# A quarter of GpSimd's residual add handed to VectorE, the reciprocal deviations copied to a fixed buffer, and two ScalarE jobs swapped, in a fused triangle-mix and expert kernel

### Which function is being tuned?

```python
xn = layer_norm(ln(x), norm_a, norm_b)
left = (xn @ Wl + bl) * sigmoid(xn @ Wlg + blg)
right = (xn @ Wr + br) * sigmoid(xn @ Wrg + brg)
out_gate = sigmoid(xn @ Wog + bog)
out = einsum('bkjd,bkid->bijd', left, right) / n
x = x + (layer_norm(out, on_a, on_b) * out_gate) @ Wo + bo
...
t = tokens(x)
logits = einsum('bsd,ed->bse', ln(t), gate_w) + gate_b
vals, idx = top_k(softmax(logits, axis=tokens), 8)
# gather the picked tokens, pool, two expert layers with gelu, scatter-add onto t
```

### What was edited?

All parts are in stage 3. (1) A new GpSimd copy, `columns`, puts the 8 reciprocal deviations per partition of step s+1 from a place that a loop register gives into `rcol`, a buffer of two fixed places; VectorE's `residual` and ScalarE's `scale_rest` take their scalar from there. (2) GpSimd's `residual_rest` adds 384 of the 512 words of the second half; VectorE adds the other 128 in a new `add_rest`, at the end of its step. (3) ScalarE's `normalise` (step s-1) goes ahead of `copy_transposed` (step s-2).

```diff
+WHOLE = 1
...
+        rcol = sb("rcol", [P, 2, 2 * TILES])
...
                 sp.wait_ge(s_ra, mark(1, s, 1))
+                sp.wait_ge(s_da, mark(1, s, 1))
                 settle(sp, s_tick_sp)
...
+            def columns(i, b):
+                s = 2 * i + b
+                pool.wait_ge(s_r3, mark(1, s - 2, 1))
+                pool.wait_ge(s_zr, mark(1, s - 2, 1))
+                nc.gpsimd.tensor_copy(rcol[:, b], rstd_tok[:, bass.ds(s * 2 * TILES, 2 * TILES)]).then_inc(s_rc, 1)
...
-                half = late_arena[:, 1, b, 1]
-                nc.gpsimd.tensor_tensor(half, half, wv[:, 2, b, 1], ALU.add).then_inc(s_ra, 1)
+                rest = late_arena[:, 1, b, 1, WHOLE * P:]
+                nc.gpsimd.tensor_tensor(rest, rest, wv[:, 2, b, 1, WHOLE * P:], ALU.add).then_inc(s_ra, 1)
...
                     if in_range(i, b, 1, STEPS):
+                        columns(*shifted(i, b, 1))
                         gate(*shifted(i, b, 1))
...
+            pool.wait_ge(s_rtc, NT * NT)
+            columns(0, 0)
             gate(0, 0)
...
             def scale_rest(i, b):
                 s = 2 * i + b
+                act.wait_ge(s_rc, mark(1, s, 1))
...
-                                                scale=rstd_tok[:, bass.ds(s * 2 * TILES + TILES + c, 1)])
+                                                scale=rcol[:, b, TILES + c:TILES + c + 1])
...
+                    if in_range(i, b, -1, STEPS):
+                        normalise(*shifted(i, b, -1))
                     if in_range(i, b, -2, STEPS):
                         copy_transposed(*shifted(i, b, -2))
-                    if in_range(i, b, -1, STEPS):
-                        normalise(*shifted(i, b, -1))
...
             def residual(i, b):
                 s = 2 * i + b
+                dve.wait_ge(s_rc, mark(1, s, 1))
...
-                                                          scalar=rstd_tok[:, bass.ds(s * 2 * TILES + c, 1)], in1=xs[:, b, 0, c],
+                                                          scalar=rcol[:, b, c:c + 1], in1=xs[:, b, 0, c],
...
+            def add_rest(i, b):
+                dve.wait_ge(s_zr, mark(1, 2 * i + b, 1))
+                some = late_arena[:, 1, b, 1, 0:WHOLE * P]
+                nc.vector.tensor_tensor(some, some, wv[:, 2, b, 1, 0:WHOLE * P], ALU.add).then_inc(s_da, 1)
...
+                if h:
+                    dve.wait_ge(s_da, mark(1, 2 * i + b, 1))
                 settle(dve, s_tick_dve)
...
                     if in_range(i, b, -3, STEPS):
                         best_values(*shifted(i, b, -3))
                         best_places(*shifted(i, b, -3))
-
-            dve.wait_ge(s_rtc, NT * NT)
+                    if in_range(i, b, 0, STEPS):
+                        add_rest(i, b)
+
             weighted(0, 0)
             pairs(dve, STEPS, stage3, drain=2)
```

More of the change, by code:

```diff
@@ L392, in build @@
         s_sin = [sem(f"s_sin{r}") for r in range(4)]
+        s_rc = sem("s_rc")
         s_c3 = sem("s_c3")
@@ L399, in build @@
         s_ra = sem("s_ra")
+        s_da = sem("s_da")
         s_v3 = sem("s_v3")
@@ L976, in _ @@
             for s_, n in ((s_bn, 1), (s_var, 1), (s_xhat, 1), (s_prod, 4), (s_acc, 1),
-                          (s_w3, 2), (s_r3, 1), (s_v3, 1), (s_m3, 2)):
+                          (s_w3, 2), (s_r3, 1), (s_da, 1), (s_v3, 1), (s_m3, 2)):
                 dve.sem_inc(s_, 2 * n)
-            for s_, n in ((s_lo2, 2), (s_rstd, 1), (s_xhp, 1), (s_lo, 2), (s_g3, 2), (s_ra, 1), (s_n3, 1), (s_k3, 1), (s_q3, 1)):
+            for s_, n in ((s_lo2, 2), (s_rstd, 1), (s_xhp, 1), (s_lo, 2), (s_rc, 1), (s_g3, 2), (s_ra, 1), (s_n3, 1), (s_k3, 1), (s_q3, 1)):
                 dve.sem_inc(s_, 2 * n)
```

### What does the profiler show before the change?

The page is one execution under the profiler, slowest core; times in us unless marked ns, Lnnn a source line. Parts: engine busy times, 40 slices in busy tenths (PEclk is TensorE's granted clock), DMA queues, the critical chain, the costliest instruction groups (busy, mean ns, idle before and its releaser), DMA issues. The chain is left out here.

```text
span 2807.4 us, 65542 instructions
## 1 busy us (share of the span) xinstructions
PE 2573.8 (92%) x15002; PEld 2097.7 (75%) x15074; DVE 2354.1 (84%) x4558; ACT 2279.8 (81%) x4430; POOL 1827.9 (65%) x1791
## 2 busy tenths in 40 slices
PE   7999999999999999899999999678898888988945
PEld 5888888888888888799999999656666666666623
DVE  6777777777777777699999999978888888888872
ACT  6888888888888888788888888768898888998940
POOL 7888888888888888200000000179999999999951
PEclk9999999999999999999999999889999999999977
DMA  5777777777777777899999999689999999999997
GB/s 194 269 269 269 269 269 269 269 269 269 269 269 270 269 270 263 321 346 351 344 353 348 349 344 353 244 308 361 357 366 354 359 354 358 365 362 360 363 343 251
DMA packets 280205, 872.96 MB, mean 311 GB/s; under 512 B 28286, under 2 KB 80656, under 8 KB 280176
## 3 DMA queue, kind: packets, MB, share of 16 engines
q1 hardware_dynamic: 276640, 871.37, 85.8%
q10 hardware_dynamic: 2896, 0.70, 0.1%
q0 software_dynamic: 640, 0.54, 0.1%
HBM read 492.97 MB, written 379.52 MB: 311 GB/s over the span
## 5 line engine op out<-in xcount | busy, mean ns | idle before, releaser
L1326 PE MATMUL banks<-x_parts,w_parts 128*128 128x512 f32 x4320 | 1067.8, 399 | 3.4 <-POOL x_parts L638 3.4
L1326 PEld LDWEIGHTS banks<-x_parts,w_parts 128*128 128x128 f32 x4320 | 791.5, 189 | 165.4 <-POOL x_parts L638 3.8
L1361 PE MATMUL banks<-left_parts,right_parts 128*128 128x384 f32 x3456 | 635.8, 340 | 19.5 <-ACT arena L867 8.5
L1361 PEld LDWEIGHTS banks<-left_parts,right_parts 128*128 128x128 f32 x3456 | 595.6, 188 | 59.5 <-issue 35.9
L1012 DVE SCALAR_TENSOR_TENSOR arena<-banks,cols,arena 128x512 f32<-128x512 f32 x576 | 407.0, 748 | 247.1 <-ACT arena L831 243.6
L1394 PE MATMUL banks<-wo_sb,arena 128*128 128x128 f32 x2304 | 405.5, 305 | 85.9 <-DVE arena L1130 85.4
L1394 PEld LDWEIGHTS banks<-wo_sb,arena 128*128 128x128 f32 x2304 | 351.0, 192 | 161.8 <-POOL arena L694 145.0
L687 POOL DMA_DIRECT2D coef<-yt x3 | 1.5, 515 | 656.5 <-DVE yt L1064 656.5
L931 ACT ACTIVATE work<-arena,rs 128x128 f32<-128x128 f32 x1152 | 352.7, 389 | 71.6 <-POOL rs L720 71.6
L694 POOL TENSOR_TENSOR arena<-arena,work 128x512 f32<-128x512 f32 x288 | 360.8, 1275 | 25.6 <-DVE arena L1120 24.3
L638 POOL TENSOR_TENSOR x_parts<-xn,x_parts 128x512 fp32r<-128x512 f32 x288 | 371.6, 1290 | 6.6 <-ACT x_parts L819 6.6
(11 more groups left out here) (207 smaller groups left out, 4110.7 us busy)
## 6 DMA issues: line engine op xcount, KB each, us to landing
arena<-in_x_dram SPq DMA_DIRECT2D x144, 512.0 KB, 3.4
left_d<-arena SPq DMA_DIRECT2D x144, 512.0 KB, 2.6
right_d<-arena SPq DMA_DIRECT2D x144, 512.0 KB, 3.4
gate_d<-arena SPq DMA_DIRECT2D x144, 512.0 KB, 4.2
arena<-right_d SPq DMA_DIRECT2D x128, 576.0 KB, 6.8
arena<-left_d SPq DMA_DIRECT2D x128, 576.0 KB, 7.8
mixed_d<-arena SPq DMA_DIRECT2D x128, 576.0 KB, 8.4
work<-mixed_d SPq DMA_DIRECT2D x144, 512.0 KB, 4.8
```

Source lines behind the costliest of these rows:

```text
L1326: last = nc.tensor.matmul(ps[2 + k][:, :], w_parts[:, wq, k], x_parts[:, xq, b, c], start=((wq, xq) == TERMS[0]), stop=((wq, xq) == TERMS[ ...
L1361: last = nc.tensor.matmul(ps[NT * b + t][:, 0:GRID], lr_parts[RIGHT][:, rq, b, k, t * P:(t + 1) * P], lr_parts[LEFT][:, lq, b, k], start=( ...
```

### How long did it take before?

| what | value |
|---|---|
| median of 3 runs (lowest to highest) | 2807.96 us (2806.54 to 2809.23) |
| profiled execution, its own time | 2809.23 us |
| span of its profile | 2807.4 us |
| 2060 to 2700 us (stage 3): PE busy | 567.79 of 640 us, granted clock 1.00 |
| the same: DVE busy | 560.39 us |
| the same: ACT busy | 574.30 us |
| the same: POOL busy | 605.83 us |
| the same: DMA share, rate | 0.98, 358 GB/s |

### Faster or slower?

New time over old: 1.0104, so slower.

| kernel | median of its runs | lowest to highest |
|---|---|---|
| before | 2807.25 us | 2805.72 to 2809.23 |
| changed | 2837.25 us | 2833.65 to 2839.62 |

The ratio is 1.0104, with a 95% interval of 1.0088 to 1.012: the change costs about 30 us, 1%. The profiled execution of the changed kernel has a span of 2836.9 us.

The account below looks back on a forecast made before the run. Two close limits were assumed, GpSimd's sum and the DMA transfers. Of GpSimd's 16 us gain half was lost behind its cast, and DMA withheld about a third of the remaining 8 us, leaving some 5 us: 2803 us, range 2790 to 2815.

Parts of the forecast that it names:

- The ScalarE swap costs nothing: ScalarE in stage 3: normalising first only moves idle time, as that job already waited for GpSimd's power; cost nothing.
- VectorE's add takes 0.2 to 0.3 us: VectorE, just ahead of the on-norm terms: the added 128-word add takes 0.2 to 0.3 us, below its PSUM form's 342 ns.
- GpSimd nets 0.11 us a step: GpSimd in stage 3: add shortened about 0.31 us, copy costs 0.20 us; 16 us over 144 steps if nothing else binds.
- The slower end: GpSimd's gate waits on VectorE in all steps, losing 0.1 us more than gained: plus 14 us, 2822 us; slower 0.21.
- the gain end where VectorE's maximum waits for GpSimd's cast: Every second stage 3 step: VectorE's longer chain meets GpSimd's shorter one about even, losing the gain; 8 of 16 us left.
- the fixed places of the scalars: Scalars read by VectorE and ScalarE in stage 3: next to no gain, as neither engine sets the pace.

### Why was the prediction wrong?

The forecast was 2803 us; the changed kernel took 2837.25 us.

**What made the kernel slower.** VectorE reaches the on-norm operation, which prepares what GpSimd's gate multiplies, too late: the gate waited 39.6 us of 640 us for it, 11.5 us before. Two parts of the change do that, and in the changed kernel either of them is enough:

| VectorE's instruction on the 128 words | ScalarE copies first (old order) | ScalarE normalises first (changed) |
|---|---|---|
| add, two SBUF operands | 2831.95 us, 1.01 (1.0071 to 1.0129) | 2837.25 us, 1.0104 (1.0088 to 1.012) |
| one SBUF operand | 2809.14 us, 1.0011 (0.9998 to 1.0024) | 2829.81 us, 1.009 (1.0073 to 1.0106) |

All four have GpSimd's 384-word add and its copy of the scalars; the ratios are to the kernel before, which took 2807 us. Taking one of the two away gives back 5 to 7 of 30 us, and the intervals overlap with that of the changed kernel; taking both away gives back nearly all.

**"The ScalarE swap costs nothing" failed.** The prediction said that the job put first, the normalising, was waiting for GpSimd's power anyway, so that the swap only moves idle time. That was true of ScalarE and of nothing behind it. In the kernel before the PSUM copy ran inside that wait. In the changed kernel it stands behind the wait and 2.46 us of normalising, so the matmuls that form the experts' logits waited for it (36.5 us in 400 us) and VectorE's maximum for the logits (28.7 us in 400 us, up to 1.0 us at a time). On the kernel before, the swap alone cost 0.54% (2820.72 us); about half of that, 6.3 us, arose in the loop, as most of VectorE's wait (61.5 us of 640 us) was slack there, and the rest behind the loop. With the swap, the one-operand instruction on VectorE, the copy of the scalars and GpSimd's shorter add together, the loop took 17.9 us more than before. What was not looked up is who waits for the copy.

**"VectorE's add takes 0.2 to 0.3 us" failed.** It does where it starts ahead of GpSimd's add: 0.27 us. Where it starts behind, it ends only 0.15 us after GpSimd's add has ended: with ScalarE's old order it then took 0.92 us or more, in the changed kernel, whose late logits let it start later, mostly 0.39 us. With this part alone on the kernel before, its median was 877 ns and the kernel took 2824.65 us (0.72% more). An instruction with one SBUF operand at the same place took 273 to 278 ns in every step. The Trainium skill, SBUF — State Buffer, sections "Who interferes with whom" and "Summary: rules for kernel authors", states that a VectorE instruction with two SBUF inputs contends with a GpSimd instruction that reads SBUF, and that the one that comes second is blocked until the first ends. The 160 held adds of the three kernels with this add agree. The other 156 show no such hold: each started 0.04 to 0.22 us before the end of GpSimd's power, which reads 8 words per partition of SBUF, by a profile whose GpSimd spans are rough, and took its 0.27 us all the same. The prediction took the 342 ns of an operation with a PSUM operand as the upper bound, and that form was not held (343 ns in the changed kernel too).

**"GpSimd nets 0.11 us a step" was mis-sized.** A quarter of 1273 ns is 0.32 us (the forecast has 0.31), but GpSimd's add fell only from 1273 to 1033 ns, and the copy took 221 ns: 0.02 us a step is left. With the one-operand instruction on VectorE and ScalarE's old order they took 1000 and 190 ns, 0.08 us a step, 12 us over the stage, and the kernel took 2809 us all the same. There GpSimd's gate waited 17.6 us in 640 us for VectorE (11.5 us before), and VectorE 18.0 us for the gate load (27.2 us before), with the DMA at 361 GB/s. Which of these withheld the 12 us was not separated.

**The slower end was named but priced too low.** The prediction had the gate waiting on VectorE in all steps, and 0.1 us a step lost on balance, 2822 us. In the changed kernel it waited 37 times in 65 steps, by up to 0.8 us: over the stage a step took 0.20 us more (6.11 against 5.91 us). The forecast had the gain end where VectorE's maximum waits for GpSimd's cast (12.5 us in 400 us before). That wait is gone from these 400 us in the changed kernel, and the maximum waits for the logits instead.

**What held.** GpSimd and the DMA were both near their limit before (GpSimd busy 605.83 of 640 us, DMA share 0.98), and the fixed places of the scalars brought no gain that shows: with the copy and the fixed places alone the kernel took 2811.99 us, 0.18% more. The places were not tried without the copy.

**What stays open.** The two instructions compared at VectorE's place differ in their operation and in what they write (128 words or 6) as well as in the number of SBUF operands, so the part of the second operand rests on the timing of the held adds and on the other instructions beside them. Writing is not what is held: the on-norm operation, which writes 512 words to SBUF with one of its tensors in PSUM, took 733 to 750 ns in the changed kernel, beside GpSimd's add too. Why GpSimd's power holds nothing is not shown. That the two causes cost together no more than either alone (1.04% against 1.00 and 0.90%) was measured; how the rhythm of a long and a short step in turn shares them out was not followed through.

### What carries over to other kernels?

Before an instruction is moved within an engine's program, ask for its own output who waits, not only whether the engine was idle: an engine that waits hides the short job in front of the wait, and behind the wait that job is late. Before work is handed from GpSimd to VectorE, count the SBUF operands of the new instruction: with two, it may last as long as what GpSimd is running, as it did beside GpSimd's add of 384 words. An operation with one operand in PSUM and one with a single operand were not held here; to place the add always ahead of GpSimd's is a third way, which was not tried. And when undoing one part of a slower change gives little back, undo two together before calling either harmless.

### What did the runs show of the hardware?

- A 128-word float32 add of two SBUF operands on VectorE took 0.27 us where it started ahead of a GpSimd add of 384 words, and up to 1.11 us where it started behind; there it ended 0.14 to 0.16 us after the GpSimd add, in 160 of 160 steps.
- The same add took 0.27 or 0.28 us where it started during GpSimd's power of 8 words (1.65 us long, 0.04 to 0.22 us of it left), in 156 of 156 steps.
- GpSimd is delayed by VectorE's add too, by little: in the changed kernel GpSimd's add, started 0.06 us after VectorE's (which had 0.21 us left), took 1.07 us where it took 1.00 us elsewhere, and its 8-word copy, started while VectorE's add was held, took 0.26 us where it took 0.19 us with the one-operand instruction.
- VectorE's operations with one operand in PSUM (343 and 739 ns) and the statistics of one SBUF operand (418 ns for 256 words, 275 ns for 128) kept their length beside GpSimd's adds and products.
- GpSimd's add went from 1273 ns for 512 words to 1000 ns for 384, 0.27 us for the 128 words taken away.
